# Edge gathers in runs of three, three and two, held until the same group's attributes are turned

## The diff under test

The wait between gathers stands before columns 0, 3 and 6 of a group instead of 0, 2, 4 and 6, and the semaphore is raised by the last of each run. Every group from the seventh on also waits until TensorE has turned the attributes of the same group. The scatters of the sorting, which use the same semaphore, keep their pairs.

```diff
+RUN_BEGINS = (0, 3, 6)
...
-        pairs_begun = sem("pairs_begun")
+        runs_begun = sem("runs_begun")
...
             def gather(g, k, width=EJ):
                 for j in range(width):
-                    if j % 2 == 0 and (not isinstance(g, int) or g > 0 or j > 0):
-                        pool.wait_ge(pairs_begun, g * (EJ // 2) + (j // 2 + SORT_PAIRS))
+                    if j in RUN_BEGINS and (not isinstance(g, int) or g > 0 or j > 0):
+                        pool.wait_ge(runs_begun, g * len(RUN_BEGINS) + (RUN_BEGINS.index(j) + SORT_PAIRS))
                         pool.sem_inc(pool_at, 1)
                     pool.indirect_dma_start(
                         out=gath[k][:, j * F:(j + 1) * F], out_offset=None, in_=p_d,
                         in_offset=bass.IndirectOffsetOnAxis(ap=src_cur[k][:, j:j + 1], axis=0),
-                        engine_sem=pairs_begun if j % 2 == 1 else None).then_inc(gath_in[k], 16)
+                        engine_sem=runs_begun if j + 1 in RUN_BEGINS + (EJ,) else None).then_inc(gath_in[k], 16)
 
             def gather_next(g, k, width=EJ):
                 pool.wait_ge(z_made, g - DEEP + 1)
                 pool.wait_ge(idx_made, g + 1)
+                pool.wait_ge(attr_turned, g + 1)
                 pool.sem_inc(pool_at, 1)
                 gather(g, k, width)
```

More of the change, by code:

```diff
@@ L930, in scatter @@
                     if paired and j % 2 == 0 and (q, j) != (SOONER, 0):
-                        pool.wait_ge(pairs_begun, (q - SOONER) * (EJ // 2) + j // 2)
+                        pool.wait_ge(runs_begun, (q - SOONER) * (EJ // 2) + j // 2)
                     pool.indirect_dma_start(
@@ L934, in scatter @@
                         in_=pm_row[:, k, j, :], in_offset=None,
-                        engine_sem=pairs_begun if paired and j % 2 == 1 else None).then_inc(pm_gone[k], 16)
+                        engine_sem=runs_begun if paired and j % 2 == 1 else None).then_inc(pm_gone[k], 16)
             for m in range(3, NSB - 2):
```

## The program it belongs to

```python
x = _layernorm(x + L0(x, edge_index, ...))          # two SAGE convolutions
row, col = edge_index
out = jnp.concatenate([x[row], edge_attr], axis=1)   # gather source rows, [206250, 64 + 64]
out = jax.nn.selu(out @ W1a + b1a) @ W1b + b1b
summed = jax.ops.segment_sum(out, col, num_segments=6250)
mean = summed / jnp.maximum(counts, 1.0)[:, None]
h = jnp.concatenate([x, mean, u[batch]], axis=1)
x = _layernorm(x + jax.nn.selu(h @ W2a + b2a) @ W2b + b2b)
```

## Baseline

| what | value |
|---|---|
| time, median of 3 runs | 3125.51 us (3123.6 to 3130.78) |
| the profiled execution's own time | 3116.19 us |
| its span | 3114.2 us |
| mean granted TensorE clock | 0.818 of full speed |
| first and last gather begin | 1275.1 and 3094.5 us |
| GpSimd busy in 1600 to 2000 us | 244.42 us, 260 gathers |
| TensorE busy in 1600 to 2000 us | 292.90 us |
| VectorE busy in 1600 to 2000 us | 179.77 us |
| DMA engines' share in 1600 to 2000 us | 0.29 |

### Its profile

How to read it: one execution, slowest core, us unless ns; L and a number is a source line. 1 busy time by engine, 2 the same in 40 slices (tenths; PEclk the granted TensorE clock), 3 DMA queues, 4 the chain that set the end, 5 groups by cost and what they waited for, 6 DMA issues and landing times.

```text
span 3114.2 us, 53194 instructions
## 1 busy us (share of the span) xinstructions
PE 2312.7 (74%) x18382; PEld 1674.2 (54%) x18382; DVE 1557.7 (50%) x3098; ACT 993.9 (32%) x2255; POOL 1815.3 (58%) x1853
## 2 busy tenths in 40 slices
PE   2999999978788898467677777877777677765643
PEld 1555555534444454356565665666565566655642
DVE  6889999823334344434444444444444444432322
ACT  3777777600000000322232222223222223222212
POOL 6346665455455555566666666666666666666664
PEclk9999999979888999668787878778877887876565
DMA  7566887855954453232232323222222322221111
GB/s 249 188 201 208 231 229 223 226 125 183 215 183 158 164 197 119 80 98 55 56 61 51 61 55 62 55 56 59 57 56 55 61 55 56 57 52 42 42 33 38
DMA packets 478172, 346.45 MB, mean 111 GB/s; under 512 B 357844, under 2 KB 428687, under 8 KB 474253
## 3 DMA queue, kind: packets, MB, share of 16 engines
q1 hardware_dynamic: 367443, 272.49, 31.3%
q0 software_dynamic: 54240, 57.23, 8.9%
q10 hardware_dynamic: 56250, 13.52, 2.1%
HBM read 200.58 MB, written 142.39 MB: 110 GB/s over the span
## 4 chain that ended last, share of the span: by engine, by line
issue 32%; POOL 13%; DMA 10%; POOLq 1%; DVE 0%; PE 0%; ACT 0%; DVEq 0%
POOL A_sb L985 13%; DMA A_sb<-source_terms,src_cur 10%; POOLq L984 0%; POOLq L983 0%; POOLq L992 0%; POOLq L993 0%; POOLq L1002 0%; PE agg_ps L1642 0%; PE u_ps L1694 0%; PE v_ps L1712 0%; PE t_ps L1703 0%; ACT A_sb L1228 0%; DVEq L2201 0%; DVE cnt_ps L2183 0%; DVE A_sb L2196 0%
## 5 line engine op out<-in xcount | busy, mean ns | idle before, releaser
L985 POOL DMA_INDIRECT A_sb<-source_terms,src_cur x1172 | 1115.5, 952 | 705.4 <-issue 491.5
L932 POOL DMA_INDIRECT sorted_edges<-pm_row,pm_to x440 | 478.0, 1086 | 308.9 <-DVE pm_to L1990 166.0
L1866 DVE TENSOR_TENSOR arena<-iota_code,arena 128x2048 f16<-128x2048 f16 (+1 forms) x392 | 438.8, 1187 | 38.1 <-PE cnt_ps L1413 35.7
L2183 DVE TENSOR_TENSOR cnt_ps<-cnt_ps,A_sb 128x512 f32<-128x512 f32 x147 | 102.1, 695 | 709.3 <-DMA A_sb<-source_terms,src_cur 686.2
L1080 ACT ACTIVATE A_sb<-cnt_ps 128x392 f32 (+1 forms) x784 | 385.3, 498 | 131.9 <-PE cnt_ps L1413 78.0
L1642 PE MATMUL agg_ps<-A_sb 128*65 128x48 f32 x2344 | 215.8, 254 | 270.1 <-DVE A_sb L2196 194.1
L1542 PE MATMUL agg_ps<-A_sb,arena 128*128 128x448 f16 x1911 | 403.3, 367 | 16.9 <-issue 14.1
L1642 PEld LDWEIGHTS agg_ps<-A_sb 128*65 128x65 f32 x2344 | 199.9, 171 | 298.5 <-DVE A_sb L2196 203.4
L1226 ACT ACTIVATE A_sb<-cnt_ps 128x512 f32<-128x512 f32 x147 | 87.5, 595 | 789.8 <-DVE cnt_ps L2183 741.8
L1413 PEld LDWEIGHTS cnt_ps<-arena 128*128 128x128 f16 x3136 | 193.0, 101 | 216.8 <-issue 168.1
L1413 PE MATMUL cnt_ps<-arena 128*128 128x98 f16 x3136 | 284.0, 215 | 33.3 <-ACT A_sb L1080 22.2
(11 more groups left out here) (308 smaller groups left out, 3457.6 us busy)
## 6 DMA issues: line engine op xcount, KB each, us to landing
counts_matrix<-A_sb SPq DMA_DIRECT2D x14, 5488.0 KB
A_sb<-counts_matrix SPq DMA_DIRECT2D x12, 5488.0 KB
arena<-in_edge_attr_dram SPq DMA_DIRECT2D x96, 256.0 KB
sorted_edges<-zrow SPq DMA_DIRECT2D x11, 1716.0 KB
A_sb<-source_terms,src_cur POOLq DMA_INDIRECT x1172
arena<-sorted_edges SPq DMA_DIRECT2D x143, 128.0 KB
overlapping_rows<-A_sb SPq DMA_DIRECT2D x1, 13056.0 KB, 39.4
A_sb<-in_edge_attr_dram SPq DMA_DIRECT2D x50, 256.0 KB
```

The lines of the kernel that those rows point to most:

```text
L932: pool.indirect_dma_start(out=sorted_d, out_offset=bass.IndirectOffsetOnAxis(ap=pm_to[:, k, j:j + 1], axis=0), in_=pm_row[:, k, j, :], in_ ...
L985: pool.indirect_dma_start(out=gath[k][:, j * F:(j + 1) * F], out_offset=None, in_=p_d, in_offset=bass.IndirectOffsetOnAxis(ap=src_cur[k][: ...
L1866: ins = dve.tensor_tensor(hot_rows[:, slots], iota_code[:, 0:n, :].unsqueeze(1).to_broadcast([P, AT_ONCE * SUB // 2, n, 2]), turned[:, bas ...
```

## Forecast, written ahead of the run

The prediction took the rate at which GpSimd starts gathers to bound the edge stage. It summed 3125.5 - 76 (one wait fewer per group) + 10 (wait for TensorE's turn) to about 3060 us, between 3042 and 3105 us.

## Measured

Slower: a run takes 4.3% more time than it did.

| | before | after |
|---|---|---|
| median of 10 runs | 3126.84 us | 3268.74 us |
| ratio, 95% interval | | 1.0433, 1.0392 to 1.0473 |
| span of the profiled execution | 3114.2 us | 3270.8 us |
| first and last gather begin | 1275.1 and 3094.5 us | 1298.6 and 3251.1 us |
| matmuls recorded in 1600 to 2000 us | 2641 | 2419 |

The change makes the kernel 4.3% slower. Between first and last gather lie 1952.5 us in place of 1819.4 us, 133 us more. The other 24 us of the profiled span lie ahead of the first gather, which the change does not touch; in the traces of this study that gather begins anywhere from 1268 to 1299 us.

The account below looks back on a forecast made before the run.

Parts of the forecast that it names:

- VectorE's 686 us of waiting for them: Edge stage: VectorE, first to use a gathered group, waits 686 us for gathers; read as GpSimd's gather starts bounding it.
- 0.52 x 146.5 groups = 76 us: Gathers of the edge stage: one of four waits per group removed saves 0.52 us, all on the path, 76 us.
- the 1.12 us ahead of the fifth gather: GpSimd's idle gap before a group's fifth gather, 1.12 us against 0.82 us at other waits; kept in the new sum.
- 11.85 us a group: Predicted gather time per group after the change: 8 x 0.945 + 5 x 0.305 + 2 x 0.82 + 1.12, from 12.4 us.
- a third gather follows at 0.30 us: Within a run of three, a third transfer can follow at the short gap; taken from scatters running without waits.
- allowed 10 us: Added cost of gathers waiting for TensorE's turn of the same group: 10 us in all, for long slots where it binds.
- The lead of 3.1 us: Turn ends 2404.13, gathers begin 2407.27 us, after a long slot; otherwise 5 to 14 us; smallest shrinks to about 1.5.
- a way to a slower kernel: TensorE falls behind in roughly 29 slots with two unit steps, each holding gathers 3 us: 87 us, 3137 us; slower 0.12.

## Afterwards

### Why the prediction was wrong

**The cause.** The change offers TensorE's chain a new group of gathered rows every 11.6 us where it was every 12.4 us. The chain of TensorE, ScalarE and VectorE, which turns them into sums, follows at 12.1 us without trouble but not at 11.6 us; and once it has fallen behind it becomes slower than it was, 13.8 us a group with the hold (the wait for TensorE's turn of the same group's attributes) and about 15 us without. That slower state is the loss: between the first and the last gather the kernel takes 1952.5 us in place of 1819.4 us. What shows it: with the runs of three alone the kernel took 3424 us, and with the same runs of three and only a pause that stretched a group to 12.5 us it took 3127 us (beside 3118 us of the kernel before). With four waits per group (runs of three, two, two and one, 12.1 us a group, no hold) it took 3068 us.

**What bounds the stage: right for the kernel before, carried over wrongly.** The prediction said that GpSimd's gathers bound the edge stage, from VectorE's 686 us of waiting for them, and so put the whole shortening on the path: "0.52 x 146.5 groups = 76 us". This is the step that failed. 686 us over 147 groups are 4.7 us of slack per group on average; the prediction took the average for room to go 0.5 us faster. What the runs showed in its place: at 11.6 us a group the chain drops out, and the gathers' idle time rises from 705 to 837 us where the sum had it fall by 76. It drops out at once and not by adding up: with the runs of three alone three groups took 87 us where they had taken 39, although the gathers had come forward by only about 5 us in all up to there. The chain's slots are not even (in the kernel before, turns were 6 to 24 us apart by their recorded ends, and in 11 of the groups with unit work the turn had ended less than 3 us ahead of the gathers), so an average says little about the tightest slot; that the tightest slots set off the fall was not tested.

**The size of a shorter gap: too small.** The prediction kept the 1.12 us ahead of the fifth gather and came to 11.85 us a group. All waits between runs in the changed kernel are 0.82 us and a group that nothing holds up takes 11.55 to 11.57 us, a saving of 0.81 us in place of 0.52. That a third gather follows at 0.30 us, taken from the scatters, held. Whether the chain would have followed at the 11.85 us of the sum is not known: 12.1 us held and 11.6 us did not, and nothing between them was tried.

**The hold: its cost alone right, its role wrong.** The prediction said that the wait for the turn mostly binds nowhere and allowed 10 us. With the hold alone, on the pairs of before, the kernel took 3131 us beside 3127 us. In the changed kernel it binds in most groups (88 of 146 group starts have a gap above 1.5 us), but it is no cost there either: without it the kernel took 3424 us, with it 3269 us. It keeps the gathers from running up to six groups ahead, so that VectorE's add starts about 5 us after a group's last gather and not about 75 us. The lead of 3.1 us, from which the prediction worked out that the wait would rarely bind, was read from the recorded end of the turn, 2404.13 us. ScalarE, idle before it, took this turn only at 2405.68 us, 1.6 us ahead of the gathers, and the smallest lead by recorded ends was 0.9 us already in the kernel before:

```profile
2405.68 0.60 ACT L1219 ACTIVATE A_sb<-t_ps 128x512 f32<-128x512 f32 x1 [0.62 <-remote]
```

The prediction did name a way to a slower kernel that is close to the measured one (TensorE falls behind in the slots with two unit steps, 3137 us), but made the hold the culprit and counted only 29 slots at 3 us; it gave this way 12%, and did not see that a chain that falls behind becomes slower and stays behind.

**What stays open.** Why the chain gets slower when it lags is not settled. The traces show the form: stretches in which TensorE issues a few matmuls at a time, mostly 0.7 to 0.8 us apart, with no wait shown, 343 us of them after and 427 us with the runs of three alone against 54 us before, and signals that reach ScalarE more than 5 us after the recorded end. With the runs of three alone and 20 of 82 matmuls per group left out the kernel still took 3240 us with 331 us of such stretches, so the number of matmuls is not the whole reason. The clock is a rival for a part of it: from 1600 to 2000 us the mean granted clock was 0.80 before, 0.76 after and 0.69 with the runs of three alone. The low clock can be what slows the chain or what a chain that stalls brings about, and no run separates the two. Nor do the runs say where between 12.1 and 11.6 us the limit lies, whether it is the mean pace or the pause ahead of a group that matters, or whether the form of the runs plays a part at the faster pace, as no run had pairs at 11.6 us.

### What to carry to other kernels

An engine that waits for its input is no proof that it could take the input faster: its mean idle time (4.7 us a group here) didn't carry a speed-up of 0.8 us a group. Before counting on a faster producer, try it at two or three paces, and look at the slots where the consumer's lead is smallest. A producer's wait can act as a regulator, and the best pace may lie just short of what the consumers can follow (here, without the hold, one wait per group put back turned +9.8% into -1.8%). When a change is two changes, measure each alone: here the one that looked like the brake was harmless, and the one that looked like the gain was the loss.

### What was not expected of the hardware

- TensorE issued 28 matmuls in 2 us, and 4 us later 7 in 2 us, at the full granted clock and with no wait shown. Within such stretches one small batch of matmuls followed the last by 0.71 to 0.78 us in over half of the cases and by about 1.45 us in most others, for matmuls of every shape there. The step of 0.73 us stood at 2.4 and at 1.2 GHz alike.
- The start of an engine that is idle and waits for a matmul is the better witness of when it was done: a recorded end was 7 us early (turn 2438.05, first user 2445.00 us).
- A chain of engines that kept up at 12.1 us a group fell behind at 11.6 us within three groups, and then took 15.1 us a group.
- A short GpSimd instruction between two gathers with a wait costs nothing up to the gap of 0.82 us: 0.57 us vanished, 1.6 us lengthened a group by 1.0 us (11.57 to 12.54 us).
